# Unread matrix products in TensorE's pauses ahead of the second and third graph layers

## The chip, the cores and the metric

The kernel runs on one core of a Trainium2 chip. The metric is the device time of one execution in microseconds (us), lower is better. TensorE multiplies matrices into the PSUM banks, VectorE (DVE) and ScalarE (ACT) do elementwise work and read PSUM, GpSimd (POOL) works from SBUF alone. TensorE's clock has two levels, 1.2 and 2.4 GHz; the profile shows the level that was granted as 0.50 or 1.00 of full speed, and shares between them where a stretch holds both.

## The reference

Four graph layers run one after the other over x (2048 nodes, 64 features) and one 2048x2048 adjacency of zeros and ones. Each layer is x = x + layer(h, adj) with h = relu(layernorm(x)). Cut to what matters:

```
L0: a = adj * softmax(k q^T / sqrt(8)), rows normalised; result = (a + a^2/2 + a^4/6) h
L1: v_i = sum over neighbours j of logmap(h_j, h_i); out = expmap(v, h)        (hyperbolic space)
L2: e = leaky_relu(s_i + t_j), masked by adj, softmax; out = elu(attention @ (h W))
L3: a = (adj == 1); out = concat(a h / degree, h) @ weight + bias
```

The text calls L0 the first layer, L1 the second, L2 the third, L3 the fourth.

## The kernel before

The nodes lie on 128 partitions in T = 16 tiles; a PSUM bank holds 512 columns (CH), and there are 8 banks. Every engine has one program, written out by hand in order, and waits on named counters (semaphores); an engine executes its instructions strictly in the order written. `mask8` is the adjacency as fp8, `idf` and `idb` are the identity in f32 and bf16.

First layer, end: `propagate` (L624) sends the features through the attention matrix; `turn_pair` (L637) turns the result back. DVE's `features_1(half)` makes the second layer's features from it in two halves: it centres, squares, signals `var_ready`, waits for ACT's square root (`std_ready` 2 and 3), and signals `feat_ready` (2, then 3, L1063).

Second layer, start, on TensorE, in this order: `b_row_of` (L677, 8 small products), `turn_pair(7)`, `operands(0)` (L540: four transposes of `feat` and four of `feat_a`), `b_row_of`, `operands(1)`, then a wait for `feat_ready` 3, `operands(2)`, `b_row_of(range(8, 16))`, `operands(3)`, and the first products `gram(0)` to `gram(5)` (L713). ACT copies the rows of `b_row_of` out of PSUM (`b_to_row`, L359, signals `brow_set`), ACT and DVE copy the operands out (L354, L1101). DVE's first step of the second layer's main loop is `hold(0)` (L1127); it needs `gram(0)` and `brow_set` 2. From `hold(0)` on, DVE, ACT, POOL and TensorE pass chunks of node pairs round; nothing in that loop waits for anything older.

Second layer, end: TensorE's `sums_back(1)` (L767) turns the sums; DVE works out the tangent vectors and the coefficients (signals `norm_a`, `coef_x`), ACT multiplies (`along_x` 1 and 2), DVE normalises (`var_ready` 4) and signals `feat_ready` 4 to 7 (L1259).

Third layer, start: TensorE transposes the features (L540), ACT copies them (L287), TensorE forms `wh_product` (L793), in two halves. DVE's `scores(0)` (L1268) waits for the first half. Then DVE works through `best_of(0, j)` for 16 tiles (L1289, L1291, some 1.3 us each) with `scores(1)` in the middle, three `best_of(1, j)`, `shift_of(0)` (L1301 to L1307), four more `best_of(1, j)`, `widen(0)` (L1314), and then one `exponent` (L1321) per unit. A unit is a tile of nodes against half of the columns. In the meantime TensorE writes one product into each of banks 0 to 3 (L805; these set the banks up for the later additions), `row_of(20)` (L810), `best_turned(0)` (L822, needs `best_ready`), `shift_rows(0)` (L810, needs DVE's `m_ready`), and then per unit `keep` (L837) and `gather` (L846, L850). ACT copies the rows (L505 signals `row1_set`, L476 signals `row2_set`), which `widen(0)` needs, and forms the exponentials (L471).

Of the kernel before, what the change touches and what calls it, by code (L numbers as in the profile page):

```python
# [16 lines left out]
CH = 512  # L17
# [64 lines left out]
def build(nc, x, adj_t, w_k, w_q, w2, w2_t, a2, w3, bias3, sel, ident, out):  # L82
    ctx = ExitStack()
    with ctx:
        def sb(name, shape, dt=F32):
            return ctx.enter_context(nc.sbuf_tensor(name, shape, dt))

        def sem(name):
            return ctx.enter_context(nc.semaphore(name))

        ps = ctx.enter_context(nc.psum_tensor("ps", [P, 8, CH], F32))

        big = sb("big", [P, T * N])
        mask8 = sb("mask8", [P, T, N], F8)
# [8 lines left out]
        idb = sb("idb", [P, P], BF16)  # L103
# [69 lines left out]
        S = {n: sem(n) for n in names}  # L173
# [362 lines left out]
        def _(pe):  # L536
            def transposes(src, g, bank, width):

                for k in range(TC):
                    last = nc.tensor.transpose(ps[0:width, bank, k * P:(k + 1) * P], src[:, TC * g + k, :], idf[:, :])  # L540
                return last
# [16 lines left out]
            for h in range(2):  # L558
                for n, w in enumerate((wk_rep, wq_rep)):
                    for g in (2 * h, 2 * h + 1):  # L560
                        pe.wait_ge(S["ht_ready"], g + 1)
                        last = nc.tensor.matmul(ps[0:KP, 4 * n + g, :], w[:, :, :], ht[:, g * CH:(g + 1) * CH],
                                                start=True, stop=True)
                    last.then_inc(S["rep_ready"], 1)
            pe.wait_ge(S["less_set"], 1)
            for m in range(2):
                for h in range(2):
                    for n, (who, done) in enumerate((("k_rounded", "k_less"), ("q_rounded", "q_less"))):
                        pe.wait_ge(S[who], 2 * m + h + 1)
                        for g in (2 * h, 2 * h + 1):  # L570
                            last = nc.tensor.matmul(ps[0:KP, 4 * n + g, :], less[0:KP, 2 * n + m, :],
                                                    rounded[n][0:KP, g * CH:(g + 1) * CH],
                                                    start=False, stop=True, skip_group_check=True)
# [31 lines left out]
            def propagate(n, j):  # L605


                k, pair = 1 + n // 2, n % 2
                if k == 1:
                    c = 2 * pair + 1  # L610
                    if (c, j) in AFTER:
                        pe.wait_ge(S["masked_v"], AFTER.index((c, j)) + 1)
                    elif j in HIDDEN:
                        pe.wait_ge(S["exp_ready"], T * c + j + 1)
                    else:
                        pe.wait_ge(S["masked_g"], MASKS.index((c, j)) + 1)
                    if pair and j == 0:
                        pe.wait_ge(S["mrow_set"], NC)
                if k > 1 and pair == 0 and j % 8 == 0:
                    pe.wait_ge(S["prod0_read"], n - 2 + j // 8 + 1)  # L620
                src = feat[:, j, 1:D + 1] if k == 1 else u_buf[k % 2][:, j, :]
                for h in range(2):
                    c = 2 * pair + h
                    last = nc.tensor.matmul(ps[h * D:(h + 1) * D, 6 + n % 2, :], src,  # L624
                                            attn[:, j, c * CH:(c + 1) * CH], start=(j == 0), stop=(j == T - 1))
                if j == T - 1:
                    last.then_inc(S["prod0_ready"], 1)
# [13 lines left out]
            for m in range(8 * NC + 8 + AHEAD):  # L641
                if m < 8 * NC:
                    group_max(m)
                n = m - 8 - AHEAD
# [15 lines left out]
            for n in range(1, 8):  # L660
                for j in range(T):
# [9 lines left out]
                            .then_inc(S["wa_ready"], 1)  # L671
                    propagate(n, j)

            def b_row_of(tiles):

                for t in tiles:
                    last = nc.tensor.matmul(ps[:, 4 + t // TC, (t % TC) * P:(t % TC + 1) * P],  # L677
                                            st[:, 6, t:t + 1].to_broadcast([P, P]), idf[:, :], start=True, stop=True)
                if tiles[-1] % 8 == 7:
                    last.then_inc(S["brow_ready"], 1)  # L680

            def operands(g):

                for n, src in enumerate((feat, feat_a[g // 2])):
                    if g >= 2:
                        pe.wait_ge(S["xa_ready"] if n else S["xt_ready"], g - 1)
                    transposes(src, g % 2 if n else g, 2 * (g % 2) + n, AUG).then_inc(S["t1_ready"], 1)


            pe.wait_ge(S["feat_ready"], 2)  # L690
            b_row_of(range(0, 4))
            turn_pair(7)
            operands(0)
            b_row_of(range(4, 8))
            pe.wait_ge(S["prod0_read"], 8)
            operands(1)
            pe.wait_ge(S["feat_ready"], 3)
            operands(2)
            b_row_of(range(8, 16))
            operands(3)  # L700

# [61 lines left out]
            def sums_back(h):  # L763

                pe.wait_ge(S["aggt_ready"], h + 1)
                for t in range(h * HT, (h + 1) * HT):
                    last = nc.tensor.transpose(ps[:, t // TC, (t % TC) * P:(t % TC) * P + AUG],  # L767
                                               agg_t[0:AUG, t * P:(t + 1) * P], idf[0:AUG, 0:AUG])
                last.then_inc(S["aggt_back"], 1)
# [13 lines left out]
                    gram(2 * p + 3)  # L783

            sums_back(1)

            def wh_product(g):
                pe.wait_ge(S["ht_ready"], NC + g + 1)
                if g == 0:
                    pe.wait_ge(S["pad_set"], 5)  # L790
                for k in range(TC):
                    t = TC * g + k
                    last = nc.tensor.matmul(ps[:, 4 + g, k * P:k * P + AUG], ht[:, t * P:(t + 1) * P], w2_sb[:, :],  # L793
                                            start=True, stop=True)
                if g % 2:
                    last.then_inc(S["wh_ready"], 1)
# [5 lines left out]
                for g in (2 * h, 2 * h + 1):  # L802
                    wh_product(g)
            for b in range(NC):
                nc.tensor.matmul(ps[:, b, :], idb[:, :], mask8[:, b, 0:CH], start=True, stop=True)  # L805

            def row_of(n, tiles, bank):

                for k, t in enumerate(tiles):
                    last = nc.tensor.matmul(ps[:, bank + k // TC, (k % TC) * P:(k % TC + 1) * P],  # L810
                                            st[:, n, t:t + 1].to_broadcast([P, P]), idf[:, :],
                                            start=True, stop=True)
                return last

            def best_turned(h):

                pe.wait_ge(S["best_ready"], h + 1)
                if h:
                    pe.wait_ge(S["row2_set"], 1)
                for k in range(HT):  # L820
                    t = h * HT + k
                    last = nc.tensor.transpose(ps[:, 4 + 2 * h + k // TC, (k % TC) * P:(k % TC + 1) * P],  # L822
                                               best[:, t * P:(t + 1) * P], idf[:, :])
                last.then_inc(S["bt_ready"], 1)

            def shift_rows(h):
                pe.wait_ge(S["m_ready"], h + 1)
                row_of(21, range(h * HT, (h + 1) * HT), 6).then_inc(S["rows_ready"], 1)
# [45 lines left out]

            pe.wait_ge(S["wh_set"], 1)
            row_of(20, range(T), 4).then_inc(S["rows_ready"], 2)
            pe.wait_ge(S["row1_set"], 1)
            best_turned(0)
            shift_rows(0)
            pe.wait_ge(S["far_set"], 1)  # L880
            for u in range(2 * T + 1):
                if u < 2 * T:
# [633 lines left out]
```

## Time and profile before

| | us |
|---|---|
| runs of the kernel before | 545.67, 541.63, 542.39 |
| their median | 542.39 |
| the profiled execution, its own time | 541.64 |
| its span, first to last instruction | 539.8 |
| around the span | 1.8 |
| mean granted clock of TensorE | 0.902 |

How to read the rows. A row of the timeline has the start, the length, the engine, the line of the kernel, the operation, what it writes and reads, the shape, the number of instructions, and in brackets how long the engine had been idle and who ended that idle time. A row of the windows has the stretch, its length, the busy time of PE, PEld (TensorE's weight loads), DVE, ACT and POOL with instruction counts, the granted clock, the DMA share and GB/s. A matmul's recorded length holds its way through the array, so two starts in a row measure its cost better than its length does. One f32 product is more than one record, so counts of records are above counts of products. Idle time of an engine that nobody waits for costs nothing.

### The profile page before, as it was taken

What the parts mean: (1) busy time and instruction counts of PE and PEld (TensorE: products, weight loads), DVE (VectorE), ACT (ScalarE), POOL (GpSimd) and SP (SyncE); (2) the same over time, 40 slices, a digit from 0 to 9 for tenths busy, and PEclk for the clock granted to TensorE, in tenths of its full rate; (3) what the DMA queues carried; (4) which work ended last, traced back from release to release, by engine and by line L of the source; (5) the groups of instructions that cost most, each with busy time, mean ns of one, the idle gap of its engine ahead of it and who ended that gap; (6) DMA issues with size and microseconds to landing.
All of it is one profiled execution on the core that took longest, in us unless ns stands there. A gap on an engine that the chain in (4) does not pass through costs nothing.

```text
span 539.8 us, 5915 instructions
## 1 busy us (share of the span) xinstructions
PE 438.9 (81%) x2220; PEld 209.3 (39%) x2225; DVE 376.6 (70%) x572; ACT 274.6 (51%) x317; POOL 161.2 (30%) x106
## 2 busy tenths in 40 slices
PE   5877889999999999633988998783265399999997
PEld 1321222233333334511555656562155212221597
DVE  5868886431101016577999999998989998678575
ACT  2377675613333112367777787725777294555310
POOL 7450555500000002136899888840000000000000
PEclk9695999999999999775899999998566689999999
DMA  8994000000000000000000000000000000000001
GB/s 299 388 424 185 1 0 1 0 1 0 1 0 1 0 1 0 1 1 0 1 1 0 1 1 1 0 1 0 2 0 0 0 1 0 2 0 2 1 1 39
DMA packets 7482, 18.35 MB, mean 34 GB/s; under 512 B 5280, under 2 KB 5408, under 8 KB 5408
## 3 DMA queue, kind: packets, MB, share of 16 engines
q1 hardware_dynamic: 6480, 17.83, 8.4%
q8 instruction: 17, 0.28, 0.2%
q10 hardware_dynamic: 976, 0.17, 0.2%
q14 instruction: 9, 0.07, 0.0%
HBM read 17.47 MB, written 0.52 MB: 33 GB/s over the span
## 4 chain that ended last, share of the span: by engine, by line
PE 49%; DVE 37%; ACT 5%; issue 4%; POOL 4%; DMA 1%; ACTq 0%; DVEq 0%; POOLq 0%
PE ps L624 21%; DVE big L1291 7%; PE ps L846 4%; PE ps L724 4%; DVE rowmax L1018 3%; DVE big L1127 3%; PE ps L903 3%; DVE ps L1321 3%; DVE big L1154 2%; PE ps L594 2%; PE ps L850 2%; DVE big L1135 2%; PE ps L540 2%; PE ps L837 2%; DVE big L1114 2%
## 5 line engine op out<-in xcount | busy, mean ns | idle before, releaser
L624 PE MATMUL ps<-big,ht 128*64 128x512 f32 x384 | 84.3, 594 | 0.0
L713 PE MATMUL ps<-big 128*128 128x512 f32 (+3 forms) x92 | 38.6, 535 | 24.2 <-DVE big L1141 24.2
L724 PE MATMUL ps<-big,feat 128*66 128x128 f32 (+3 forms) x368 | 58.2, 314 | 0.0
L256 POOL TENSOR_TENSOR big<-big 128x1024 f32<-128x1024 f32 x16 | 43.6, 2726 | 32.1 <-ACT big L379 32.0
L1037 DVE TENSOR_TENSOR ht<-ps,st 128x512 f32<-128x512 f32 x6 | 4.1, 692 | 69.6 <-PE ps L637 69.6
L471 ACT ACTIVATE big<-ps,st 128x1024 f32<-128x1024 f32 x32 | 35.6, 1114 | 29.4 <-PE ps L837 29.3
L724 PEld LDWEIGHTS ps<-big,feat 128*66 128x66 f32 x368 | 43.3, 138 | 17.8 <-issue 14.3
L624 PEld LDWEIGHTS ps<-big,ht 128*64 128x64 f32 x384 | 26.9, 137 | 51.3 <-issue 51.3
L1321 DVE SCALAR_TENSOR_TENSOR ps<-big,st 128x1024 f32<-128x1024 f32 x32 | 41.3, 1293 | 7.8 <-ACT big L471 7.0
L1018 DVE TENSOR_REDUCE rowmax<-ps 128x1 f32<-128x1024 f32 x32 | 38.0, 1221 | 10.2 <-PE ps L584 9.2
L317 ACT ACTIVATE big<-ps 128x512 f32 (+1 forms) x64 | 35.1, 595 | 16.4 <-PE ps L594 9.3
L339 ACT COPY rounded<-ps 128x512 f32<-128x512 f32 x8 | 4.7, 585 | 73.4 <-PE ps L624 73.4
L241 POOL TENSOR_TENSOR big<-big,mask 128x512 f32<-128x512 f32 x28 | 30.7, 1115 | 36.8 <-ACT big L317 36.8
L269 POOL TENSOR_TENSOR big<-big,mask 128x1024 f32<-128x1024 f32 (+7 forms) x27 | 40.6, 1522 | 2.4 <-DVE big L1154 2.4
L1291 DVE SCALAR_TENSOR_TENSOR big<-mask,st,big 128x1024 f32<-128x1024 fp8e4 x30 | 38.5, 1283 | 0.8
L846 PE MATMUL ps<-big 128*64 128x512 f32 x128 | 35.4, 632 | 0.3 <-ACT big L471 0.2
L247 POOL MEMSET big<- 64x1024 f32 x4 | 3.6, 947 | 104.0 <-PE ps L624 104.0
L540 PE MATMUL ps<-idf,feat 128*64 128x128 f32 (+1 forms) x64 | 12.8, 362 | 24.6 <-DVE feat L1259 17.9
L376 ACT ACTIVATE big<-big,eps_col 128x1024 f32<-128x1024 f32 x17 | 19.5, 1150 | 25.7 <-DVE big L1141 25.7
L624 PE MATMUL ps<-big,feat 128*64 128x512 f32 x128 | 31.2, 606 | 0.0
L435 ACT ACTIVATE big<-mask 128x2048 fp8e4<-128x2048 fp8e4 x16 | 29.9, 1904 | 0.0
L1154 DVE TENSOR_TENSOR big<-big 128x1024 f32<-128x1024 f32 x17 | 27.8, 1638 | 1.8 <-POOL big L261 1.4
(239 smaller groups left out, 794.2 us busy)
## 6 DMA issues: line engine op xcount, KB each, us to landing
big<-in_adj_t SPq DMA_DIRECT2D x16, 1024.0 KB, 21.5
xs<-in_x SPq DMA_DIRECT2D x1, 512.0 KB, 4.5
out<-xs SPq DMA_DIRECT2D x4, 128.0 KB, 2.0
idf<-in_ident ACTq DMA_DIRECT2D x1, 64.0 KB, 3.2
w_sb<-in_w ACTq DMA_DIRECT2D x1, 32.0 KB, 10.7
bias_sb<-in_bias ACTq DMA_DIRECT2D x1, 32.0 KB, 13.4
sel_sb<-in_sel ACTq DMA_DIRECT2D x1, 2.0 KB, 4.1
wkq<-in_w_k ACTq DMA_DIRECT2D x1, 2.0 KB, 4.1
```

Of the source, the lines that this page charges most:

```text
L256: nc.gpsimd.tensor_tensor(two("dist", b), two("dist", b), two("inv_s", b), ALU.mult)\
L269: nc.gpsimd.tensor_tensor(two("w_up", b)[:, s * P:(s + n) * P], two("w", b)[:, s * P:(s + n) * P], mask8[:, j, i * P:(i + n) * P], ALU.mul ...
L317: nc.scalar.activation(attn[:, j, bass.ds(c * CH, CH)], ps[:, 4 + j % 2, :], ACT.Exp, scale=EMB ** -0.5).then_inc(S["exp_ready"], 1)
L471: nc.scalar.activation(p_ring[u % R2].rearrange("p (b c) -> p b c", b=2), z_bank(u), ACT.Exp, bias=st[:, 17, j:j + 1]).then_inc(S["pe_read ...
L624: last = nc.tensor.matmul(ps[h * D:(h + 1) * D, 6 + n % 2, :], src, attn[:, j, c * CH:(c + 1) * CH], start=(j == 0), stop=(j == T - 1))
L713: last = nc.tensor.matmul(gram_bank(c)[:, s * P:(s + k) * P], xa[:, j * P:(j + 1) * P], xt[:, i * P:(i + k) * P], start=True, stop=True)
L724: return nc.tensor.matmul(ps[0:AUG, bank, (i % TC) * P:(i % TC + k) * P], src, w, start=first, stop=True, skip_group_check=True)
L846: nc.tensor.matmul(ps[c * D:(c + 1) * D, 4 + 2 * h, :], wh[:, j, :], p_ring[u % R2][:, c * CH:(c + 1) * CH], start=(j == 0), stop=(j == T ...
L1018: dve.tensor_reduce(rowmax[:, g // 2, g % 2:g % 2 + 1], ps[:, b:b + 2, :], mybir.AxisListType.XY, ALU.max).then_inc(S["gmax_read"], 1)
L1154: dve.tensor_tensor(two("w", b), two("atn", b), two("inv_s", b), ALU.mult).then_inc(S["w_ready"], 1)
L1291: ins = dve.scalar_tensor_tensor(b, m, st[:, 22, j:j + 1], b, ALU.mult, ALU.max)
L1321: dve.scalar_tensor_tensor(z_bank(u), row_1[:, a].rearrange("p (b c) -> p b c", b=2), st[:, 19, j:j + 1], row_2[:, a].rearrange("p (b c) - ...
```

## The change

A helper `fill_with_mask(bank, n)` issues n products of the bf16 identity with 512 columns of the mask into a PSUM bank whose content nobody reads. It is called at three sites:

- Site one, ahead of the second layer's products: 7 after `operands(1)`, then a wait for `std_ready` 3, then 6 more, before the wait for `feat_ready` 3.
- Site two, after `sums_back(1)`: 12, then 6 after `norm_a` 1, 6 after `coef_x` 1, 4 after `along_x` 1, 5 after `along_x` 2, 2 after `var_ready` 4. Each of these is a new wait of TensorE.
- Site three, ahead of the third layer's first units: the one product per bank 0 to 3 becomes four; 8 after `row_of(20)`, 6 after the wait for `row1_set`, 8 after `best_turned(0)`, 7 after `shift_rows(0)`.

```diff
+            def fill_with_mask(bank, n):
+
+                for k in range(n):
+                    nc.tensor.matmul(ps[:, bank, :], idb[:, :], mask8[:, 0, 0:CH], start=True, stop=True)
+
...
             operands(1)
+            fill_with_mask(7, 7)
+            pe.wait_ge(S["std_ready"], 3)
+            fill_with_mask(7, 6)
             pe.wait_ge(S["feat_ready"], 3)
             operands(2)
             b_row_of(range(8, 16))
...
             sums_back(1)
+            fill_with_mask(5, 12)
+            for who, count, n in (("norm_a", 1, 6), ("coef_x", 1, 6), ("along_x", 1, 4), ("along_x", 2, 5),
+                                  ("var_ready", 4, 2)):
+                pe.wait_ge(S[who], count)
+                fill_with_mask(5, n)
...
             for b in range(NC):
-                nc.tensor.matmul(ps[:, b, :], idb[:, :], mask8[:, b, 0:CH], start=True, stop=True)
+                fill_with_mask(b, 4)
...
             row_of(20, range(T), 4).then_inc(S["rows_ready"], 2)
+            fill_with_mask(3, 8)
             pe.wait_ge(S["row1_set"], 1)
+            fill_with_mask(3, 6)
             best_turned(0)
+            fill_with_mask(3, 8)
             shift_rows(0)
+            fill_with_mask(5, 7)
             pe.wait_ge(S["far_set"], 1)
```

## Rows read from the trace of the kernel before

**Rows 1.** The page's 40 slices of 13.5 us: granted clock in tenths.

```profile
PEclk9695999999999999775899999998566689999999
```

**Rows 2.** Windows, site one: stretch, busy time by engine, granted clock.

```profile
218.00:221.00 3.00, 0.03 (x1) 0.03 (x1) 2.78 (x9) 1.11 (x1) 0.03 (x1) 0.79 0.00 0
...
224.00:227.00 3.00, 3.00 (x18) 2.90 (x18) 0.00 (x0) 0.66 (x1) 0.00 (x0) 0.57 0.00 0
```

**Rows 3.** Timeline, site one, all engines.

```profile
212.65 0.60 PE L540 MATMUL ps<-idf,feat 128*66 128x128 f32 x4
213.52 1.06 PE L677 MATMUL ps<-idf,st 128*128 128x128 f32 x8
214.41 0.60 PE L540 MATMUL ps<-idf,feat 128*66 128x128 f32 x4
217.60 0.21 ACT L282 ACTIVATE st<-st 128x8 f32<-128x8 f32 x1 [1.01 <-DVE st L959]
220.97 1.06 PE L540 MATMUL ps<-idf,feat 128*66 128x128 f32 x4 [5.53 <-DVE st L1063]
222.68 3.62 PE L677 MATMUL ps<-idf,st 128*128 128x128 f32 x16
226.34 1.02 ACT L359 ACTIVATE big<-ps 128x1024 f32<-128x1024 f32 x1 [3.69 <-PE ps L677]
227.21 7.36 PE L713 MATMUL ps<-big 128*128 128x512 f32 x18
228.39 0.75 DVE L1127 SCALAR_TENSOR_TENSOR big<-big,st,ps 128x512 f32<-128x512 f32 x1 [0.21 <-PE ps L713]
```

**Rows 4.** Timeline of PE, two idle stretches inside the second layer.

```profile
248.92 2.07 PE L713 MATMUL ps<-big 128*128 128x512 f32 x2 [14.35 <-DVE big L1141]
...
357.01 1.12 PE L756 MATMUL ps<-idf,big 128*128 128x128 f32 x6 [1.92 <-DVE big L1114]
```

**Rows 5.** Windows over those two idle stretches.

```profile
236.00:239.00 3.00, 0.00 (x0) 0.00 (x0) 2.86 (x5) 0.89 (x3) 2.07 (x1) 0.64 0.01 3
...
356.00:359.00 3.00, 1.91 (x12) 1.36 (x13) 3.00 (x4) 0.19 (x1) 2.53 (x3) 1.00 0.00 0
```

**Rows 6.** Windows, site two and the third layer's start.

```profile
374.00:388.00 14.00, 0.00 (x0) 0.00 (x0) 12.55 (x38) 10.27 (x24) 0.00 (x0) 0.50 0.00 1
388.00:392.00 4.00, 3.48 (x16) 3.00 (x17) 3.77 (x9) 2.39 (x3) 0.00 (x0) 0.50 0.02 4
```

**Rows 7.** Timeline, the third layer's start, all engines.

```profile
388.52 1.92 PE L540 MATMUL ps<-idf,feat 128*64 128x128 f32 x8 [17.88 <-DVE feat L1259]
389.62 0.58 ACT L287 COPY ht<-ps 64x512 f32<-64x512 f32 x1 [0.38 <-PE ps L540]
390.25 3.68 PE L793 MATMUL ps<-w_sb,ht 128*128 128x66 f32 x16
393.97 0.23 DVE L1268 TENSOR_SCALAR st<-ps,st 128x8 f32<-128x8 f32 x1 [0.71 <-PE ps L793]
```

**Rows 8.** DVE's waits, 386 to 451 us: the total, the times, the longest.

```profile
DVE st L1268 <- PE ps L793: 0.7, 1, 0.7
```

**Rows 9.** Timeline, the third layer up to its first unit, all engines.

```profile
398.92 1.89 PE L805 MATMUL ps<-mask,idb 128*128 128x512 fp8e4 x4
406.23 6.05 PE L810 MATMUL ps<-idf,st 128*128 128x128 f32 x32 [5.41 <-ACT big L501]
415.89 1.94 PE L822 MATMUL ps<-idf,big 128*128 128x128 f32 x8 [3.62 <-DVE big L1291]
419.08 1.22 DVE L1301 TENSOR_REDUCE st<-ps 128x8 f32<-128x1024 f32 x1
421.23 3.62 PE L810 MATMUL ps<-idf,st 128*128 128x128 f32 x16 [3.40 <-DVE st L1307]
424.89 1.01 ACT L476 COPY big<-ps 128x1024 f32<-128x1024 f32 x1 [7.10 <-PE ps L810]
426.37 1.22 DVE L1314 TENSOR_TENSOR big<-big 128x1024 f32<-128x1024 f32 x1
```

## The prediction, made before the changed kernel ran

> **What bounds the kernel now.** I read the granted clock first, in the page's 40 slices, because the change only adds work that nobody reads: what it can alter is TensorE's clock and TensorE's queue. The clock is 9 tenths or full nearly everywhere; the low digits stand in three places: early, around 216 to 260 us, and from 375 to 435 us [rows 1]. Sites one, two and three lie in the second and third of these. Then I went to the windows to place the edges, then to the timeline of all engines in the same stretches, and asked one question of each slow matmul: who waits for it? A slow matmul that nobody waits for is worth nothing.
>
> At site one somebody does. TensorE is idle for 5.53 us while DVE makes the second half of the features [rows 3]. In the window 218 to 221 the clock is 0.79, so (1 - 0.79) / 0.5 x 3 = 1.3 us of it are at 1.2 GHz: it fell near 219.7. In 224 to 227 it is 0.57, so 0.4 us of it are at 2.4 GHz: it rose near 226.6 [rows 2]. Everything from `operands(2)` at 220.97 up to `gram(0)` at 227.21 therefore ran at the low level, and it is a straight chain: DVE's `hold(0)` starts at 228.39, 0.21 us after it was free, released by `gram(0)`; ACT's copy at 226.34, which it needs too, had waited 3.69 us for the same products [rows 3]. The reader is to see that DVE starts the whole second layer's loop with TensorE's preamble right in front of it.
>
> At site two TensorE is idle 17.88 us and comes back at 0.50 [rows 6, 7]. Behind it DVE waits once, 0.71 us, for the first half of the third layer's products [rows 7]. That is all that DVE waits for TensorE between 386 and 451 us [rows 8]. In that stretch DVE's own work sets the end, so at site three a faster TensorE has nobody to serve.
>
> **The change part by part.** One added product first. It has the operands of L805: four took 1.89 us at the low level, 0.47 us each with the last one's way through the array [rows 9]; at 2.4 GHz I take half, 0.24 us.
>
> *Site one, the clock.* 7 products from 215.44 at 0.24 us end at 217.1. ACT's root ends at 217.81 [rows 3], 6 more end near 219.3, and `feat_ready` comes at 220.97. The pauses left are 0.7 and 1.7 us instead of one of 5.5. Is that short enough? The trace has a pause of 1.92 us at 355.1 to 357.0 through which the clock stayed 1.00, and one that began at 248.92 - 14.35 = 234.57 in which it was already down for 0.36 / 0.5 = 72% of the window 236 to 239, that is from about 236.8, 2.3 us on [rows 4, 5]. The longer of the two left pauses is nearer the first row, but here two pauses come close after each other, and at 355 there was only one. I take it that the clock holds, and keep the other case as a rival.
>
> *Site one, the worth.* Before: 220.97 to 227.21 = 6.24 us for `operands(2)`, sixteen records of L677 twice the eight of the earlier call, and `operands(3)`. At full clock the trace has the same calls: `operands(0)` from 212.65 to 213.52 = 0.87 us, eight records of L677 from 213.52 to 214.41 = 0.89 us [rows 3]. So 0.87 + 2 x 0.89 + 0.87 = 3.52 us, and 6.24 - 3.52 = 2.7 us are gained. Do the other two things that `hold(0)` needs come earlier as well? ACT's copy of the rows needs the last L677: 220.97 + 0.87 + 1.78 + 0.2 = 223.8, plus 1.02 us = 224.8, and `gram(0)` would now be ready at 228.39 - 2.7 = 225.7. So `gram(0)` stays the last, and the whole 2.7 us arrive at DVE. Nothing behind it has a fixed time: the loop only waits for itself, and POOL's clearing of memory that starts at `feat_ready` 3 is no part of what I move. Bounds: 0 (the clock falls anyway) to 2.7 us. In between lies an execution in which the slow stretch before the change was shorter than here; this one shows nearly the whole chain at the low level, so 2.7 is the top end.
>
> The Trainium skill has a rule against this step: in "TensorE: Matmul & The Clock Gate", Part 4 on transposes, the full clock does not engage for transposes. Then `operands` would stay slow and only the sixteen records of L677 would gain, 3.42 - 1.78 = 1.6 us. The trace disagrees: four transposes took 0.60 us at 214.41 and 1.06 us at 220.97 [rows 3], so they follow the granted clock.
>
> *Site one, the cost.* The new wait for `std_ready` 3 has behind it only the six products and the wait for `feat_ready` 3, which comes 3.2 us later. Even at the low level thirteen products are 6.1 us from 215.44, and the last six end by 217.81 + 2.8 = 220.6, before 220.97. Cost nothing; if that cover were gone, up to 0.4 us.
>
> *Site two.* 12 products end near 373.5, then 3 us to `norm_a`, and the clock falls by the row of 2.3 us [rows 4, 5]. From `coef_x` at about 380.2 on, 15 products at 0.47 us are 7 us of nearly unbroken work up to 386 or 387, so it may well be up again; then some pause again up to 388.52. I give even odds that `operands` of the third layer start at 2.4 GHz. Worth: DVE's 0.71 us [rows 7] is all there is. The chain is four transposes (1.10 us up to ACT's copy at 389.62), the copy 0.58, and half of L793's halved 3.68 us; with L793 alone at full clock it ends near 390.25 + 1.9 = 392.2, before DVE is free at 393.26, so the wait goes whole; with only the transposes faster it ends near 393.5 and 0.5 us are gained. Bounds 0 to 0.7, I take 0.4. The five new waits hold nothing but the products behind them, and the last one, `var_ready` 4 near 387.2, leaves two products, 0.9 us at most, before 388.52: covered.
>
> *Site three.* Sixteen products instead of four end latest at 398.92 + 16 x 0.47 = 406.4 against 406.23, when `wh_set` comes [rows 9]; 0 to 0.2 us and nobody waits. `row_of(20)` shortens from 6.05 towards 3 us, `shift_rows(0)` from 3.62 to 1.8, but `best_turned(0)` ends at 417.83 for a reader that comes at 419.08 without waiting, and the rows' copy ends at 425.90 for a reader that comes at 426.37 without waiting [rows 9]. DVE had been busy all the time. Gain 0. The first `keep` and `gather` are faster too, and again DVE doesn't wait up to 451 us [rows 8]. Late next is DVE's own work.
>
> **Sum.** 2.7 + 0.4 + 0 = 3.1 us off the profiled execution's 541.64 = 538.5. The median of the runs is 0.75 above that execution, so 539.3.
>
> **The rivals.**
> *The clock falls in site one's left pauses.* For it: two pauses lie close together, with only 1.5 us of products between them, and the pause of 1.7 us is close to the 2.3 us at which the clock was down [rows 4, 5]. It would then be low near 221 and rise some 3 us into dense work; at most half of the chain gains, 0 to 1.4 us, with site two 0 to 1.8. Time 540.6 to 542.4.
> *The queue bites at site three (the slower side).* If the clock stays low there in spite of the products, each block stands in front of real work. From 412.28: 8 products to 416.0, 6 to 418.9, `best_turned(0)` to 420.8, and `shift_of(0)` is 1.7 us late; 8 more to 424.6, `shift_rows(0)` to 428.2, its copy to 429.2, `widen(0)` 2.8 us late [rows 9]. It decides once `best_turned(0)` ends after 419.08. Without site one's gain that is 545.2, with it 542.1. Against it: 6 us of dense L810 precede, the blocks only make that stretch longer.
> *It works and more.* The start of the loop falls otherwise to the clock: DVE's main loop met a slow `gram` at 248.92 that took 2.07 us for two records [rows 4]. Another microsecond or two: 537.0 to 538.3.
> *The change doesn't do what it says*, because the added products don't hold the clock anywhere: 542.4.
>
> **How the numbers follow.** Forecast (clock held at site one, 538.5 to 540.5) 0.57; left-pause rival 0.22; no effect 0.06; queue rival 0.05; more than forecast 0.10. A measurement of this kernel tells about 1%, 5.4 us, from no change, and its three runs lie 4 us apart. The range reaches from the last rival's gain to no effect with some scatter of the median, 537.2 to 542.8. Faster by over 1% needs under 537.0: 0.07. Slower by over 1% needs over 547.8, more than the queue rival gives: 0.02. The rest, 0.91, is within 1%.
>
> **What the changed profile would show.** Clock 1.00 from 218 to 227; `operands(2)` to `gram(0)` in 3.5 us; the interval from `feat_ready` 3 (first L540 after the pause) to `hold(0)` 4.7 instead of 7.4 us; the interval from `hold(0)` to the end shorter by no more than 0.7 us; L1268 without its wait; L810 in half its time with DVE as busy as before. The prediction is wrong if the clock falls before `operands(2)`, if DVE's loop returns the 2.7 us by waiting for ACT or POOL, if L1301 or L1314 begins to wait, or if other places of the kernel, which the change doesn't touch, meet another clock.

## Result: 3.1 us faster, on two of the three sites

| | median, us | lowest to highest | executions |
|---|---|---|---|
| before | 542.67 | 540.04 to 545.79 | 20 |
| changed | 539.61 | 537.02 to 544.33 | 20 |

The ratio is 0.9948, with a 95% interval of 0.9926 to 0.9970: a gain of 0.5%, clear of no change but within the 1% that was called "same". The ratio is an estimate over the executions, not the quotient of the two medians. The forecast was 539.3. The profiled execution of the changed kernel took 539.33 us, its span is 537.5 and its mean granted clock 0.943 (0.902 before).

The page of the changed kernel, 40 slices of 13.4 us, answers to [rows 1]. The seventeenth of them, around 221 us, is 9 tenths (7 before); around 375 to 400 us the fives and sixes are mostly gone:

```profile
PEclk8598899999999999986899999999969899999999
```

Windows of the changed kernel at site one and behind it (stretch, busy time by engine, granted clock, DMA share), where [rows 2] had 0.79 and 0.57:

```profile
219.00:222.00 3.00, 1.47 (x6) 0.51 (x6) 2.86 (x9) 1.27 (x1) 0.00 (x0) 1.00 0.00 0
222.00:225.00 3.00, 2.87 (x26) 2.87 (x27) 0.76 (x3) 0.58 (x1) 1.80 (x1) 1.00 0.02 5
225.00:228.00 3.00, 2.92 (x13) 1.57 (x12) 1.79 (x4) 1.49 (x2) 0.00 (x0) 1.00 0.00 0
...
238.00:241.00 3.00, 0.00 (x0) 0.00 (x0) 1.44 (x3) 2.97 (x4) 1.40 (x1) 0.50 0.00 0
```

The timeline of the same stretch, which answers to [rows 3]. The added lines shift numbers: L677 is now the added product, L682 is `b_row_of`, L721 is `gram`, L1144 is `hold`:

```profile
216.44 1.67 PE L677 MATMUL ps<-mask,idb 128*128 128x512 fp8e4 x7
218.76 0.21 ACT L282 ACTIVATE st<-st 128x8 f32<-128x8 f32 x1 [1.01 <-DVE st L976]
219.02 1.47 PE L677 MATMUL ps<-mask,idb 128*128 128x512 fp8e4 x6 [0.91 <-ACT st L282]
222.13 0.63 PE L540 MATMUL ps<-idf,feat 128*66 128x128 f32 x4 [1.64 <-DVE st L1080]
223.03 1.95 PE L682 MATMUL ps<-idf,st 128*128 128x128 f32 x16
225.02 1.02 ACT L359 ACTIVATE big<-ps 128x1024 f32<-128x1024 f32 x1 [1.64 <-PE ps L682]
225.69 6.49 PE L721 MATMUL ps<-big 128*128 128x512 f32 x14
226.87 0.75 DVE L1144 SCALAR_TENSOR_TENSOR big<-big,st,ps 128x512 f32<-128x512 f32 x1 [0.21 <-PE ps L721]
```

The pauses left are 0.91 and 1.64 us. From the first L540 to the first L721 it is now 3.56 us (6.24 before), and to `hold(0)` 226.87 - 222.13 = 4.74 us (7.42 before). The row of L682, 1.95 us for sixteen records against 3.62, is the same fact in one row.

At the third layer's start, which answers to [rows 7], DVE's first step has no bracket any more: it waits for nobody.

```profile
387.02 1.06 PE L540 MATMUL ps<-idf,feat 128*64 128x128 f32 x8 [0.68 <-DVE feat L1276]
388.31 2.00 PE L806 MATMUL ps<-w_sb,ht 128*128 128x66 f32 x16 [0.23 <-ACT ht L287]
391.67 0.22 DVE L1285 TENSOR_SCALAR st<-ps,st 128x8 f32<-128x8 f32 x1
```

### The profile page after: what moved, and what is told of

Its sections match the earlier page's. It is cut to its first block, busy times and chain, and to the rows that moved or that the text cites. A ratio compares the mean times of both kernels' runs of the same rounds, so it can differ in the third digit from the quotient of the medians.

```text
span 537.5 us, 6092 instructions
## 1 busy us (share of the span) xinstructions
PE 450.5 (84%) x2309; PEld 210.2 (39%) x2314; DVE 376.9 (70%) x572; ACT 274.5 (51%) x317; POOL 160.8 (30%) x106
## 4 chain that ended last, share of the span: by engine, by line
PE 48%; DVE 38%; ACT 5%; issue 4%; POOL 4%; DMA 1%; ACTq 0%; DVEq 0%; POOLq 0%
PE ps L624 21%; DVE big L1308 7%; PE ps L859 4%; PE ps L732 4%; DVE rowmax L1035 3%; DVE big L1144 3%; PE ps L920 3%; DVE ps L1338 3%; PE ps L594 2%; DVE big L1171 2%; PE ps L863 2%; PE ps L721 2%; DVE big L1152 2%; PE ps L850 2%; DVE big L1158 2%
## 5 line engine op out<-in xcount | busy, mean ns | idle before, releaser
L624 PE MATMUL ps<-big,ht 128*64 128x512 f32 x384 | 84.3, 594 | 0.0
L721 PE MATMUL ps<-big 128*128 128x512 f32 (+3 forms) x92 | 38.3, 531 | 24.7 <-DVE big L1158 24.6
L624 PEld LDWEIGHTS ps<-big,ht 128*64 128x64 f32 x384 | 26.9, 137 | 51.3 <-issue 51.3
L677 PE MATMUL ps<-mask,idb 128*128 128x512 fp8e4 x93 | 26.0, 428 | 8.6 <-DVE st L1225 3.1
L624 PE MATMUL ps<-big,feat 128*64 128x512 f32 x128 | 31.2, 606 | 0.0
L584 PE MATMUL ps<-q_part,k_part 128*128 128x512 bf16 x62 | 20.2, 410 | 10.9 <-DVE rowmax L1035 7.4
```

Source lines behind the costliest of these rows:

```text
L721: last = nc.tensor.matmul(gram_bank(c)[:, s * P:(s + k) * P], xa[:, j * P:(j + 1) * P], xt[:, i * P:(i + k) * P], start=True, stop=True)
```

## Where the time of an execution lies

The executions of one kernel lie 7 us apart, more than the change is worth. So the trace was cut at four marks that every version has: the first L624 of the first layer, the start of POOL's clearing of `ht`, which is released by `feat_ready` 3, `hold(0)`, and `scores(0)` (the first step of DVE that reads the third layer's products). One profiled execution of each kernel, in us; "wait" is DVE's wait for TensorE ahead of `scores(0)` and part of the column before it. "To the end" is the rest of the span, which is known to 0.1 us, so a few hundredths there mean nothing:

| kernel | first L624 | feat_ready 3 | to hold(0) | to scores(0) | wait | to the end | span |
|---|---|---|---|---|---|---|---|
| before | 80.7 | 220.97 | 7.42 | 165.58 | 0.71 | 145.83 | 539.8 |
| changed | 81.9 | 222.13 | 4.74 | 164.80 | 0 | 145.83 | 537.5 |
| e1, site one | 84.0 | 224.29 | 4.73 | 167.43 | 0.71 | 145.85 | 542.3 |
| e2, site two | 80.6 | 220.82 | 7.36 | 164.81 | 0 | 145.91 | 538.9 |
| e3, site three | 80.0 | 220.30 | 6.67 | 165.57 | 0.72 | 146.06 | 538.6 |
| e4, one and two | 82.4 | 222.68 | 4.74 | 166.75 | 0.71 | 145.83 | 540.0 |
| e5, short fill | 84.7 | 224.99 | 7.18 | 164.72 | 0 | 145.91 | 542.8 |
| e6, closed pause | 85.5 | 225.77 | 4.73 | 166.74 | 0.72 | 145.86 | 543.1 |
| e7, long block | 79.5 | 219.79 | 4.74 | 164.78 | 0 | 146.29 | 535.6 |
| e8, loop start | 79.0 | 219.24 | 4.73 | 163.82 | 0 | 145.91 | 533.7 |
| e9, change again | 81.3 | 221.52 | 4.74 | 164.78 | 0 | 145.86 | 536.9 |
| e10, site one again | 84.8 | 225.04 | 4.73 | 167.48 | 0.71 | 145.85 | 543.1 |
| e11, all pauses | 80.0 | 221.42 | 4.73 | 164.24 | 0.28 | 146.21 | 536.6 |
| e12, head too | 78.9 | 220.59 | 4.74 | 163.87 | 0 | 145.90 | 535.1 |

The stretch from the first L624 to `feat_ready` 3 is 140.3 us in twelve of the fourteen (141.4 and 141.7 in e11 and e12). The head ahead of it, which no site touches and only e12 changes, spreads from 79.0 to 85.5 us in the other thirteen. Read across a row, the parts tell what a site did in that execution, whatever the head cost.

## The experiments

Each was timed in five rounds beside the kernel before on the same chip. The times are medians of 8 to 12 executions against 28 to 35 of before, and their intervals are about 0.3% (1.7 us) to either side, so the parts above decide more than the ratios do.

**e1, site one alone.** Edit: the changed kernel without the products of sites two and three (the 12 of site two and its loop; at site three one product per bank again, and none of the 8, 6, 8 and 7).

```diff
-            fill_with_mask(5, 12)
...
-                fill_with_mask(b, 4)
+                nc.tensor.matmul(ps[:, b, :], idb[:, :], mask8[:, b, 0:CH], start=True, stop=True)
...
-            fill_with_mask(3, 8)
...
```

> Only the products of site one (7, wait for std_ready 3, 6). Theory: site one carries nearly all of the change; feat_ready 3 to hold(0) takes 4.7 us against 7.4 before, L1268's counterpart still waits about 0.7 us for TensorE; the time falls by 2.0 to 2.7 us against before, ratio about 0.995 to 0.996. Rival (the gain comes from the later sites or from a clock elsewhere): ratio within 0.999 to 1.001.

Measured: 541.55 us against 542.05, ratio 0.9988 (0.9954 to 1.0023). The part from `feat_ready` 3 to `hold(0)` is 4.73 us as expected, the wait of 0.71 us is there as expected, but the ratio lies outside the expected 0.995 to 0.996 and next to the rival's 0.999 to 1.001; the interval reaches both. `hold(0)` to `scores(0)` is 1.85 us longer than before. That asked for a repeat.

**e10, site one again.** Same kernel.

> Site one alone once more, as its first timing gave 0.9988 (0.9954 to 1.0023) where 0.995 to 0.996 was expected. Theory (site one is worth 2 to 2.7 us in every execution and the first timing had more slow heads than its base): ratio 0.994 to 0.997, parts in the profile 4.7 us and 145.8 us. Rival (what site one gives is given back behind hold(0)): ratio over 0.998, and hold(0) to scores(0) longer than 165.6 us.

Measured: 541.19 us against 542.45, ratio 0.9973 (0.9943 to 1.0002). 4.73 us again. `hold(0)` to `scores(0)` is 167.48 us, which is what the rival expected; the ratio lies between the two. The timeline of e1 shows two places. One is 38 us behind `hold(0)`. The granted clock was low from about 256.6 to 263.4 us there, twice as long as in the kernel before (257.3 to 260.7), and DVE then waits for a `gram`. The first row is e1's `hold` (L1135 there), the second the same step in the kernel before, which waits for nobody:

```profile
267.39 0.75 DVE L1135 SCALAR_TENSOR_TENSOR big<-big,st,ps 128x512 f32<-128x512 f32 x1 [0.61 <-PE ps L721]
...
266.07 0.73 DVE L1127 SCALAR_TENSOR_TENSOR big<-big,st,ps 128x512 f32<-128x512 f32 x1
```

Counted from `hold(0)` that is 38.37 us against 37.68, so 0.69 us later; e10 has the same 0.69, the other kernels with site one do not. The other 1.2 us come at the second layer's end: the pause ahead of L764 (`turn_weights`) is 1.93 us, as [rows 4] has it, but what follows is slow:

```profile
358.35 1.42 PE L764 MATMUL ps<-idf,big 128*128 128x128 f32 x6 [1.93 <-DVE big L1122]
359.57 4.83 PE L732 MATMUL ps<-big,feat 128*66 128x384 f32 x22
```

In the changed kernel the same 22 records take 3.42 us. The clock was still 1.00 in the pause and fell at about 359.0, 0.7 us behind its end. Why this hits site one's executions is taken up below.

**e2, site two alone.** Edit: the loop of site two and its 12 products stay; site one is taken out as below, site three as in e1.

```diff
-            fill_with_mask(7, 7)
-            pe.wait_ge(S["std_ready"], 3)
-            fill_with_mask(7, 6)
```

> Only the products of site two. Theory: DVE's wait of 0.7 us ahead of scores(0) goes, and nothing else on DVE's path moves: at most 0.8 us, ratio 0.9985 to 1.000; feat_ready 3 to hold(0) stays near 7.4 us. Rival (site two holds the clock into the third layer and is worth more): 2 us or more, ratio under 0.997.

Measured: 541.78 us against 542.05, ratio 1.0002 (0.9975 to 1.0030). `hold(0)` to `scores(0)` is 164.81 us, 0.77 shorter than before, and nothing else moved. Four rows of its timeline show it; ACT's two copies now follow each other without a gap and DVE comes without waiting:

```profile
388.34 1.06 PE L540 MATMUL ps<-idf,feat 128*64 128x128 f32 x8 [0.68 <-DVE feat L1269]
389.00 1.06 ACT L287 COPY ht<-ps 64x512 f32<-64x512 f32 x2
389.64 2.00 PE L803 MATMUL ps<-w_sb,ht 128*128 128x66 f32 x16 [0.23 <-ACT ht L287]
392.99 0.22 DVE L1278 TENSOR_SCALAR st<-ps,st 128x8 f32<-128x8 f32 x1
```

**e3, site three alone.** Edit: only the products of site three stay; sites one and two are taken out whole, their waits too.

```diff
-            fill_with_mask(7, 7)
...
-            fill_with_mask(5, 12)
...
```

> Only the products of site three. Theory: worth nothing, as DVE's own work sets the end from scores(0) to the unit at 451 us: the interval from L1268's counterpart to the end of the span stays 145.8 us within 0.3; ratio 0.999 to 1.001. Queue rival: widen(0) begins later and that interval is longer by up to 2.8 us, ratio up to 1.005.

Measured: 542.94 us against 542.05, ratio 1.0014 (0.9983 to 1.0045). The end part is 146.06 us, 0.2 longer than before, `widen(0)` 32.41 us after `scores(0)` as in every kernel but e7. No gain and no queue. The kernel's first unit ran at the low level in spite of the products:

```profile
421.70 1.67 PE L677 MATMUL ps<-mask,idb 128*128 128x512 fp8e4 x7
421.90 1.01 ACT L476 COPY big<-ps 128x1024 f32<-128x1024 f32 x1 [6.12 <-PE ps L815]
424.95 1.22 DVE L1323 TENSOR_TENSOR big<-big 128x1024 f32<-128x1024 f32 x1
...
427.61 1.01 PE L842 MATMUL ps<-big,rounded 128*128 128x512 fp8e4 x2 [4.23 <-issue]
```

ACT's copy is ready at 422.91, DVE comes for it 2.0 us later: a faster `shift_rows(0)` (2.05 us here, 3.62 before) only makes the copy wait longer. The 0.2 us are one wait of DVE for ACT's exponential, which the kernel before doesn't have:

```profile
441.53 1.29 DVE L1330 SCALAR_TENSOR_TENSOR ps<-big,st 128x1024 f32<-128x1024 f32 x1 [0.26 <-ACT big L471]
```

**e4, sites one and two.** Edit: as e1, with site two left in.

> Sites one and two, site three as before the change. Theory: the same time as the whole change, 2.5 to 3.4 us under before, ratio 0.994 to 0.996. Rival (site three is worth something of its own): slower than the whole change by 1 us or more, 540.5 us or above where the whole change has 539.6.

Measured: 541.39 us against 542.05, ratio 0.9976 (0.9948 to 1.0003), 541.39 where the theory wanted the whole change's 539.6. By the ratio the rival (site three is worth 1 us or more) isn't excluded; by the parts it is: the end part is 145.83 to 145.91 us without site three (before, e1, e2, e4, e10) and in six executions with it (changed, e5, e6, e8, e9, e12); the remaining three with it are longer. What e4's profiled execution lacks lies elsewhere: the clock fell at about 357.6 us, 1.5 us behind the end of the pause ahead of `turn_weights` (354.14 to 356.06), and again at 388 us, so `scores(0)` waited 0.71 us. Windows of e4 over the first of these; in the pause itself the clock is still 1.00:

```profile
353.00:357.00 4.00, 2.00 (x15) 1.48 (x14) 3.97 (x5) 2.21 (x3) 1.58 (x3) 1.00 0.00 0
357.00:361.00 4.00, 4.00 (x16) 2.88 (x15) 3.97 (x7) 0.00 (x0) 1.79 (x2) 0.58 0.00 0
361.00:365.00 4.00, 4.00 (x37) 3.62 (x36) 3.73 (x13) 0.00 (x0) 0.00 (x0) 1.00 0.00 0
```

Against before, whose wait of 0.71 us it shares, `hold(0)` to `scores(0)` is 166.75 - 165.58 = 1.2 us longer.

**e5, site one without its second part.**

```diff
             fill_with_mask(7, 7)
-            pe.wait_ge(S["std_ready"], 3)
-            fill_with_mask(7, 6)
             pe.wait_ge(S["feat_ready"], 3)
```

> The whole change without site one's second part (no wait for std_ready 3 and none of its 6 products), so TensorE pauses 4.0 us ahead of operands(2) instead of 0.9 and 1.6. Theory (what matters is the length of the pause left in front of the chain): the clock falls before or in the chain, feat_ready 3 to hold(0) takes 5.5 to 7.4 us and most of site one's 2.7 us is lost; time 541 to 542. Rival (the first block alone holds it): 4.7 us, 539.6.

Measured: 541.68 us against 542.46, ratio 0.9971 (0.9940 to 1.0002). In the trace the gain of site one is nearly gone, 7.18 us instead of 4.74:

```profile
224.99 1.06 PE L540 MATMUL ps<-idf,feat 128*66 128x128 f32 x4 [4.01 <-DVE st L1078]
225.84 1.06 PE L540 MATMUL ps<-idf,k_part 128*66 128x128 f32 x4
226.69 3.59 PE L682 MATMUL ps<-idf,st 128*128 128x128 f32 x16
230.11 0.61 PE L540 MATMUL ps<-idf,feat 128*66 128x128 f32 x4
...
232.17 0.75 DVE L1142 SCALAR_TENSOR_TENSOR big<-big,st,ps 128x512 f32<-128x512 f32 x1 [0.21 <-PE ps L719]
```

With one pause of 4.01 us in front, sixteen records take 3.59 us again, and the transposes change from 1.06 to 0.61 us within one chain when the clock comes back. So site one needs the six products behind `std_ready` 3. Whether it needs the seven ahead of them too was not tested.

**e6, site one's pauses closed.**

```diff
-            fill_with_mask(7, 7)
+            fill_with_mask(7, 10)
             pe.wait_ge(S["std_ready"], 3)
-            fill_with_mask(7, 6)
+            fill_with_mask(7, 13)
```

> The whole change with longer blocks at site one: 10, then 13 after std_ready 3, which leaves pauses of about 0.2 and 0.3 us. Theory (the clock is held already in most executions of the changed kernel): the same or up to 0.7 us faster than the whole change, the interval from feat_ready 3 to hold(0) 4.7 us. Left-pause rival (in many executions the clock falls in the pauses): 1 us or more faster than the whole change, 538.5 or less. Queue rival: the 13 products delay operands(2), interval over 4.9 us.

Measured: 539.92 us against 542.46, ratio 0.9937 (0.9905 to 0.9969); 4.73 us, `operands(2)` undelayed. That is the changed kernel's time, as the theory expected; the left-pause rival wanted 538.5 or less. With the seven profiled executions that have 7 and 6 products (changed, e1, e4, e7 to e10), all at 4.73 or 4.74 us, that rival is out.

**e7, a block of 32 in front of `shift_rows(0)`.**

```diff
             best_turned(0)
-            fill_with_mask(3, 8)
+            fill_with_mask(3, 32)
             shift_rows(0)
```

> The whole change with 32 instead of 8 products after best_turned(0), so that a block stands in front of shift_rows(0). Theory: 32 products take 6.9 us at full clock and end near 421.3, shift_rows(0) begins 2.4 us later than now, its copy ends near 426.0 and widen(0), which now begins 0.5 us after that copy, begins 1.9 us late or more; time 1.5 to 2.5 us above the whole change. Rival (the rows have more room than the trace shows): less than 0.5 us.

Measured: 538.93 us against 542.46, ratio 0.9946 (0.9908 to 0.9983). The mechanism is there, and small:

```profile
412.06 7.07 PE L677 MATMUL ps<-mask,idb 128*128 128x512 fp8e4 x32
418.97 1.95 PE L823 MATMUL ps<-idf,st 128*128 128x128 f32 x16
420.95 1.01 ACT L476 COPY big<-ps 128x1024 f32<-128x1024 f32 x1 [8.42 <-PE ps L823]
422.09 1.23 DVE L1331 TENSOR_TENSOR big<-big 128x1024 f32<-128x1024 f32 x1 [0.43 <-ACT big L476]
```

DVE's `widen(0)` waits for the first time, 0.43 us, and the steps behind it come 0.4 us later (end part 146.29 us). `shift_rows(0)` begins 2.4 us after DVE's signal instead of at once, but it takes 1.95 us where the changed kernel has 3.59, at the high clock instead of the low one. The expected 1.9 us left that out. That the long block is what kept the clock up is not shown: with 8 products `shift_rows(0)` took 2.05 us in e3 and e11, 2.8 to 3.3 in e5, e6 and e8, and 3.6 in e9 and e12.

**e8, products in the loop's first pause too.** They stand ahead of `gram(8)`, in the pause of 14.35 us [rows 4].

```diff
+                if p == 3:
+                    fill_with_mask(7, 4)
+                    for count, n in ((3, 7), (4, 10), (5, 10), (6, 12)):
+                        pe.wait_ge(S["p_ready"], count)
+                        fill_with_mask(7, n)
```

> The whole change and products into bank 7 in TensorE's pause of 14.3 us at the start of the second layer's loop, ahead of gram(8): 4, then 7, 10, 10 and 12 after p_ready 3, 4, 5 and 6. Theory: gram(8) runs at full clock, its two records take 1.1 instead of 2.07 us, DVE's wait of 1.6 us for it shrinks to about 0.6, and 1 to 2 us are gained on the whole change: 537.5 to 538.6. Rival (DVE waits for ACT or POOL a little later instead): within 0.5 us of the whole change.

Measured: 539.44 us against 542.46, ratio 0.9938 (0.9906 to 0.9969). DVE's wait at `gram(8)` in the changed kernel, and the two records and the wait in e8:

```profile
249.50 0.75 DVE L1144 SCALAR_TENSOR_TENSOR big<-big,st,ps 128x512 f32<-128x512 f32 x1 [1.57 <-PE ps L721]
```

```profile
244.50 1.12 PE L721 MATMUL ps<-big 128*128 128x512 f32 x2 [1.07 <-DVE big L1163]
...
245.67 0.75 DVE L1149 SCALAR_TENSOR_TENSOR big<-big,st,ps 128x512 f32<-128x512 f32 x1 [0.62 <-PE ps L721]
```

The wait shrinks by 0.95 us and `hold(0)` to `scores(0)` by 0.98, to 163.82 us: nothing is given back. By the median it is within 0.2 us of the changed kernel, where 1 to 2 were expected.

**e9, the changed kernel again.** No edit.

> The changed kernel itself once more, beside the next three and to see the parts of its time in a second profiled execution. Theory (the scatter of about 6 us between executions comes from the first layer's head, which no site touches, and each part behind it is fixed but for the clock): start of the first L624 anywhere from 79 to 86 us, then 140.3 us to feat_ready 3, 4.7 us to hold(0), 164.8 us to scores(0), 145.8 us to the end. Rival (site one holds only sometimes): feat_ready 3 to hold(0) over 5.5 us here.

Measured: 540.39 us against 542.45, ratio 0.9950 (0.9919 to 0.9982). The parts are those of the first profiled execution to 0.03 us, as the table shows.

**e11, all pauses seen.** e6 and e8 together, and six products in the pause ahead of `turn_weights`:

```diff
+                    if p == NB + 1:
+                        pe.wait_ge(S["p_ready"], NCH)
+                        fill_with_mask(0, 6)
                     turn_weights(2 * (p - W_LAG))
```

> The whole change, site one with 10 and 13 products, the products ahead of gram(8) (4, 7, 10, 10, 12), and 6 products into bank 0 in TensorE's pause of 1.9 us near 355 us. Theory: three places at which the clock was seen to fall are closed; hold(0) to scores(0) 163.6 to 163.9 us and never 166 or more; time 1 to 2 us under the changed kernel. Rival (the slow stretch near 358 was no matter of that pause): the interval is again 1 us or more longer in executions with it, time as the changed kernel's within 0.7 us.

Measured: 538.44 us against 542.45, ratio 0.9920 (0.9885 to 0.9955), 2.0 us under e9 on the same chip. `hold(0)` to `scores(0)` is 164.24 us, of which 0.28 is DVE's wait, against an expected 163.6 to 163.9; the clock had fallen at 386 us, just ahead of the third layer, which site two doesn't prevent. Behind the pause ahead of `turn_weights`, now filled, the clock stayed up here and in e12. Without products it did so in eight executions of twelve, so two are too few to show that they hold it.

**e12, the first layer's head too.** e11 and, besides, unread products of `q_part` with itself in bank 6 during the head:

```diff
                 if m < 8 * NC:
                     group_max(m)
+                if m < 8 + AHEAD:
+                    fill_early(1)
...
+                    if c < 2:
+                        fill_early(4)
                     pe.wait_ge(S["mcol_ready"], c + 1)
...
                     last.then_inc(S["mrow_ready"], 1)
+                    if c < 2:
+                        fill_early(4)
```

> The run before and, in the first layer's head, one product of 512 columns into bank 6 after each of the first ten pairs of maximum products, and 4 ahead of each of the waits for mcol_ready and mrow_set of the first two chunks. Theory (the head's scatter comes from the clock between 38 and 74 us): the first L624 starts at 79 us or earlier, no execution shows the group 4 us above the others, time 2 us or more under the run before. Queue rival (at the low clock the added products delay the maximum products, on which DVE waits): the first L624 starts later than 80 us, time 1 us or more above it.

Measured: 538.65 us against 542.45, ratio 0.9916 (0.9881 to 0.9950), the same as e11 and not 2 us under it. In the trace the head's clock is up where e6, the execution with the longest head, had it down. Windows of e6 first, then of e12:

```profile
50.00:60.00 10.00, 8.12 (x22) 2.27 (x21) 6.65 (x11) 2.98 (x6) 2.19 (x2) 0.50 0.00 1
60.00:69.00 9.00, 7.34 (x30) 1.99 (x29) 8.38 (x11) 6.51 (x12) 5.31 (x5) 0.98 0.00 1
69.00:74.00 5.00, 4.22 (x15) 1.45 (x14) 3.12 (x3) 2.43 (x5) 1.33 (x2) 0.66 0.00 0
```

```profile
50.00:60.00 10.00, 9.44 (x42) 3.10 (x41) 7.91 (x9) 7.71 (x15) 6.73 (x7) 1.00 0.00 0
60.00:69.00 9.00, 7.67 (x35) 2.57 (x34) 7.06 (x9) 5.32 (x11) 2.95 (x3) 1.00 0.00 1
69.00:74.00 5.00, 4.75 (x20) 1.28 (x19) 4.77 (x6) 4.01 (x8) 4.63 (x5) 1.00 0.00 0
```

Its first L624 is at 78.9 us, the earliest of all, and its slowest of 8 executions is 540.68; but e8 (slowest 542.02) and e11 (541.80) have no execution above 543 either, without help in the head, so what e12 adds is not shown by times. In its profiled execution the clock was low at 78.5 to 81.9 us, and `feat_ready` 3 came 141.7 instead of 140.3 us after the first L624. e11 has nearly the same (low at 79.0 to 82.4, 141.4 us) without products in the head, so they aren't its cause. The queue rival is out.

## Why the prediction was right, and where it wasn't

**Site one, the clock.** The step was that pauses of 0.7 and 1.7 us leave the clock up. They measured 0.91 and 1.64 us, and it held in all seven profiled executions with that code. Without the second block it fell (e5, pause 4.01 us). Shown.

**Site one, the worth.** 2.7 us by the sum 6.24 - 3.52; measured 7.42 - 4.74 = 2.68 in the trace. It was called the top end, and that is right: the same stretch is 6.67 us in e3 and 7.36 in e2, kernels without site one, so its worth in an execution is 1.9 to 2.7 us. The full-clock rows of the same calls at 212 to 214 us [rows 3] were the price to the tenth, transposes included: four transposes take 0.60 to 0.63 us here at clock 1.00.

The Trainium skill says in "TensorE: Matmul & The Clock Gate", Part 4, that the full clock doesn't engage for transposes. The changed kernel's trace disagrees again: 0.63 us for four at clock 1.00, against 1.06 at 0.50 [rows 3].

**Site one, the cost.** Nothing, and nothing was delayed: even 23 products (e6) leave the interval at 4.73 us. The bound for the low level had a slip: seven products of 0.47 us from 215.44 end at 218.7, not by 217.81, so six more end near 221.5, some 0.6 us after `feat_ready` 3. At the high clock, which all these executions had, it doesn't matter.

**Site two.** The term of 0.4 us was an even chance of 0.7. In the first profiled execution it was the whole: 165.58 - 164.80 = 0.78 us, a little over the 0.7 that was named as the most. Of ten profiled executions with site two, DVE waited not at all in seven, 0.28 us in one and 0.71 or 0.72 in two (e4, e6). So the term was sized too low, by some 0.15 us on average. The place, DVE's one wait for TensorE, was right. The clock came back earlier than argued: in the changed kernel it was low from about 374.4 to 377.8 us and then up to 391.5, not up again only near 387.

**Site three.** Worth nothing, as forecast: the end part is 145.83 us before and after. The reason given, that nobody waits for TensorE there, is right; the sign "L810 in half its time" is only half met. `row_of(20)` took 3.84 us (6.05 before), but `shift_rows(0)` still took 3.59 (3.62), as the clock was low from 418.8 to 422.2 us. And "DVE doesn't wait up to 451 us" held for TensorE in the executions of before and of the change, but in e3 and e11 DVE waited 0.26 and 0.32 us for ACT's exponential, and their end parts are 0.2 and 0.3 to 0.4 us longer. In both the clock was low from about 425 to 435 us, over the first units. That the low clock is the cause was read from the clocks and not tested.

**The sum.** 3.1 us were forecast, 3.06 measured between the medians. The agreement to a tenth is partly luck: in the pair of profiled executions the parts give 2.68 + 0.78 = 3.46 us, of which a head 1.16 us later takes its share, and the spans differ by 2.3.

**The rivals.** The left-pause rival and "doesn't do what it says" are refuted by the row of 4.74 us. "It works and more" by the loop's start didn't come by itself (the clock fell at 237.9 and `gram(8)` still cost DVE 1.57 us), but the mechanism exists and is worth 0.98 us when it is served (e8). The condition of the queue rival, blocks at the low clock, wasn't met: the eight products ahead of `shift_rows(0)` took 1.89 us, not 3.8. Its place is right: 32 products there cost 0.4 us, where 1.9 were expected (e7).

**What failed.** Two readings. The pause of 1.92 us through which the clock stayed up was taken as a safe length. One row can't show that: with the same pause of the same code, 1.92 or 1.93 us ahead of `turn_weights`, the clock fell in e1, e4, e6 and e10, 0.7 to 1.6 us behind its end, at a cost of 1.2 us. That the pause is the cause of the fall is argued from its place and not shown. Site one's 1.64 us held seven times of seven, but it was justified by a row that is a matter of the execution. And the text named "other places of the kernel meet another clock" only as a last remark, with nothing of its size, although the three runs lay 4 us apart; the table shows that the head alone moves by 6.5 us.

**Open.** Site one alone is worth 1.9 to 2.7 us at its place, but the medians of 24 executions (e1, e10) show 0.5 and 1.3 us. In both profiled ones the clock fell near 360 us (1.2 us) and was low for longer near 260 us (0.7 us), which together take 1.9 of the 2.7 us back. From `feat_ready` 3 to `scores(0)` 173.00 - 172.16 = 0.84 us is left in e1, and that is near what its medians show. In e4 and e6 it fell near 360 us too; in the changed kernel, e7, e8 and e9, which have site one as well, it didn't, nor in the four without it (before, e2, e3, and e5, which keeps the first block alone). Whether site one makes that fall likelier or four executions of eight are chance can't be told from one profile each. So what site one is worth by itself in the time of a whole execution stays open, though its 1.9 to 2.7 us at its place are shown. Nor is it settled why e4, whose missing site three is worth nothing in the parts, timed 1.8 us above the changed kernel; their intervals overlap.

## The best version

e11 (538.44 us, 0.9920) and e12 (538.65 us, 0.9916) are the fastest that ran, some 2 us under the changed kernel's 540.39 on the same chip. The 95% intervals of e11 and of the changed kernel overlap, so that step itself isn't shown by the times; the mechanism of one part of it, 0.98 us at the loop's start, is shown by the trace of e8.

## What to carry to other kernels

In this kernel unread products paid only at a pause behind which another engine waits for TensorE's next work: look for the bracket "<-PE" on the busy engine right after the pause, price it with rows of the same calls at full clock, and leave the other pauses alone. Cover the last microseconds ahead of the work; a block at the pause's start with 4 us behind it was worth nothing here (e5). Where executions lie further apart than the gain, cut each trace at marks that all versions have and compare the parts.

## What the runs showed of the hardware

- The clock's level behind a given pause is not a property of the pause: after 1.92 to 1.93 us at one and the same place it stayed up in eight profiled executions of twelve. In the other four it was still 1.00 in the pause and fell 0.7 to 1.6 us behind its end, in the middle of work (e4: at 357.6 us, back at 361.0).
- Transposes in f32 (L540) follow the granted clock: four took 1.06 us at the low level and 0.61 within the same chain after the clock had risen (e5).
- Added 512-column products cost 1.47 us for six and 1.67 us for seven at full clock, with the last one's way through the array. DVE didn't become slower beside them in the place that was looked at: its reads of PSUM in the tangent part (512 elements per partition, L1216, before L1199) take 0.68 us with and without them.
- The head ahead of the first L624 differs with the clock in at least three places, with the same code. It took 79.0 us in e8, with the clock back up at 54 us, and 85.5 us in e6, with it low to 60 and again from 70.6 to 74.0 us. Already at 22 us the first 16 transposes took 1.91 us in e8 and 3.59 in e6. The five executions with 1.91 us there (e3, e7, e8, e11, e12) have the five shortest heads, 78.9 to 80.0 us; the four with the second low stretch near 70 us (e1, e5, e6, e10) have the four longest, 84.0 to 85.5. What makes the clock differ there between executions is not known.

```profile
21.82 1.91 PE L540 MATMUL ps<-idf,feat 128*64 128x128 f32 x16 [1.69 <-DVE feat L1007]
...
22.22 3.59 PE L540 MATMUL ps<-idf,feat 128*64 128x128 f32 x16 [1.02 <-DVE feat L1002]
```
